# Cutting a convolution stage's bulk transfers into pieces issued between the blocks

## Chip, cores and metric

One core of a Trainium2 chip runs the whole program. The metric is device time in microseconds (us) for one execution, shown as the median of several executions.

## What is computed

The input x is 16 images of 64 x 64 pixels with 96 channels, float32. Layer 0, the part that matters here, is

```
x = x + L0_conv(gn(x))                    # gn: group norm over 32 groups of 3 channels
# L0_conv, by image and channel:
xu = upsample_rfft(x)                     # twice the rows and columns, band-limited
h  = xu @ W1.T + b1                       # 96 -> 384 channels
h  = coef0 + coef1 * h + coef2 * h * h    # by hidden channel
h  = h @ W2.T + b2                        # 384 -> 96 channels
out = lowpass_rfft(h)[::2, ::2]           # back to 64 x 64
```

Layer 1 (attention in the Fourier domain over the 4096 pixels of an image, then a quantised feed-forward part) reads the result. The change doesn't touch it.

## The kernel before, in words

The program runs four stages one after the other: `conv_layer` (layer 0, its result goes to the DRAM tensor `t1`), `attention_rows`, `attention_columns`, `finish`. Between the first two a barrier stands (L153 of the program): the second starts when the convolution's last store has landed.

**Tiling of the convolution.** Images go in 8 pairs (p), image b = 0 or 1 of a pair; n = 2p + b. The resampled grid is 96 x 96, worked through in NB = 24 blocks of 4 rows each (i = 0 to 23). TensorE does for each block: `widen` (three float32r products of 97 x 128 by 384, for three chunks of hidden channels), `narrow` of the block before (36 small matmul instructions, in the trace's count), in even blocks `columns_up` for a block ahead, and one "fill" that uses the spare PSUM bank: `rows_down` of the image before in blocks 6 to 11 (six steps f, of 512 columns), `columns_down` of this image from block 12 on (twelve steps x, the last two fall in block 23 and in block 1 of the next image). In odd blocks 1 to 19 of an image with b = 1, `rows_up` for the next pair is added (80 matmul instructions a block, fewer in the last). ScalarE computes `lin`, VectorE the product `s`, the sum `v` (`keep_narrow`, L719; it counts the semaphore `v_free` up once a block), the copy `u` of a down step (L730), and the `residual` sums (L738; each counts `r_free` up). GpSimd splits the normalised values in a high and a low part (`split`), and, in images with b = 0, copies the x of the next pair from `xl` to `xc` in channel order, one sixteenth a block, from block REORDER_AT = 6 on (`by_channel`, L359). VectorE takes group statistics of these from block 8 on (L667).

**Transfers.** SP alone issues DMAs, in the order that is written out in `image` (L304): at the start of an image with b = 0 the whole `xl` of the next pair, 3 MB in one transfer (L259), as soon as GpSimd has freed the tile; then the last down step's `send` and `load_z` of the image before; then `store` (L276), which waits for all six residual sums and writes `res` to `t1` in two transfers of 768 KB, one for each half of the width; then the sends x = 0 and 1 of this image; then `load_res` (L266), which waits until those stores have landed and loads `res` with x again, two transfers of 768 KB; then for k = 1 to 5 `load_z(k-1)` and two sends each. A `send` (L284) takes one down step from `u` to the DRAM scratch `zt` (two transfers of 96 KB) and waits for VectorE's copy; `load_z` (L294) waits for two sends to land and brings 384 KB back, in runs of 384 bytes. There are four slots of `u`, so VectorE's copy of step x waits only for the send of step x - 4.

`all_images` (L243) unrolls the first and the last pair, and runs the six pairs between in a hardware loop of three turns, two pairs a turn.

Of the kernel before, what the change touches and what calls it, by code (L numbers as in the profile page):

```python
# [13 lines left out]
IMAGES, SIDE, C = 16, 64, 96  # L14
PAIRS = IMAGES // 2
ROW = SIDE * C
# [16 lines left out]
NB = GRID // RB  # L33
# [88 lines left out]
def conv_layer(nc, x, w, k, t1, zt, inv1, inv2):  # L122
# [10 lines left out]
    RW = SIDE // 2  # L133
    NR = RW * C // 512
    GN_STEPS = 10
    GN_AT = 3, 4
    REORDER_AT, STATS_AT = 6, 8
    DOWN_AT = {12 + x: x for x in range(ND - 2)} | {NB - 1: ND - 2, NB + 1: ND - 1}
    ROWS_AT = {6 + f: f for f in range(NR)}
    CROWS = 4 * RB  # L140
# [12 lines left out]
    with ctx:  # L153
# [15 lines left out]
        xl = sb("xl", [128, ROW])  # L169
# [13 lines left out]
        res = sb("res", [128, RW * C])  # L183
# [20 lines left out]
        begun = sem("begun")  # L204
# [5 lines left out]
        x_loaded = sem("x_loaded")  # L210
        xl_free = sem("xl_free")
        xc_ready, xc_free = sem("xc_ready"), sem("xc_free")
        res_loaded = sem("res_loaded")
        t1_stored = sem("t1_stored")
# [40 lines left out]

        @block.sync
        def _(sp):
            def load_x(p):
                sp.dma_start(xl[:, :], x_pair[bass.ds(p, 1), :, :].rearrange("o p n -> (o p) n")).then_inc(x_loaded, 16)  # L259

            def part(pairs, p, b, half):

                return pairs[bass.ds(p, 1), SIDE * b:SIDE * (b + 1), RW * C * half:RW * C * (half + 1)]\
                    .rearrange("o p n -> (o p) n")

            def load_res(p, b, first):  # L266

                if not first:
                    sp.wait_ge(t1_stored, 32 * (2 * p + b))

                sp.sem_inc(begun, 1)
                for half in range(2):
                    sp.dma_start(res[SIDE * half:SIDE * (half + 1), :], part(x_pair, p, b, half))\
                        .then_inc(res_loaded, 16)

            def store(p, b):  # L276

                sp.wait_ge(r_free, NR * (2 * p + b) + NR)

                sp.sem_inc(begun, 1)  # L280
                for half in range(2):
                    sp.dma_start(part(t1, p, b, half), res[SIDE * half:SIDE * (half + 1), :]).then_inc(t1_stored, 16)

            def send(p, b, x):  # L284

                n = 2 * p + b
                sp.wait_ge(d_free, ND * n + x + 1)

                sp.sem_inc(begun, 1)
                for rp in range(2):  # L290
                    at = RB * C * (2 * (x % 2) + rp)
                    sp.dma_start(zt[x // 2, :, at:at + RB * C], u[SIDE * rp:SIDE * (rp + 1), x % US, :])                        .then_inc(u_sent[x % US], 16)

            def load_z(p, b, k):  # L294

                n = 2 * p + b
                for x in (2 * k, 2 * k + 1):
                    sp.wait_ge(u_sent[x % US], 32 * (ND // US * n + x // US + 1))

                    sp.sem_inc(begun, 1)  # L300
                sp.dma_start(z[CROWS * k:CROWS * (k + 1), :].rearrange("p (w c) -> p w c", c=C),
                             zt[k, :, :].rearrange("w (p c) -> p w c", c=C)).then_inc(z_loaded, 16)

            def image(p, b, par, first, more):  # L304

                pp, pb_ = (p, 0) if b else (p - 1, 1)
                if b == 0 and more:
                    sp.wait_ge(xl_free, p + 1)

                    sp.sem_inc(begun, 1)  # L310
                    load_x(p + 1)
                if not first:
                    send(pp, pb_, ND - 1)
                    load_z(pp, pb_, ND // 2 - 1)
                    store(pp, pb_)
                for x in range(2):
                    send(p, b, x)
                load_res(p, b, first)
                for k in range(1, ND // 2):
                    load_z(p, b, k - 1)  # L320
                    for x in range(2 * k, min(2 * k + 2, ND - 1)):
                        send(p, b, x)

            load_x(0)
            for tile, source in PRE:
                sp.dma_start(full(tile), source).then_inc(loaded, 16)
            all_images(sp, image)
            send(PAIRS - 1, 1, ND - 1)
            load_z(PAIRS - 1, 1, ND // 2 - 1)
            store(PAIRS - 1, 1)  # L330
            sp.wait_ge(t1_stored, 32 * IMAGES)

        @block.gpsimd
        def _(pool):
            nc.gpsimd.memset(xn[C:C + 1, :, :], 1.0).then_inc(ones_set, 1)
            pool.wait_ge(ones_set, 1)
            for slot in range(XS):
                nc.gpsimd.tensor_copy(x_hi[C:C + 1, slot, :], xn[C:C + 1, slot % 2, :]).then_inc(ones_set, 1)
                pool.wait_ge(ones_set, 2 * slot + 2)
                nc.gpsimd.tensor_tensor(x_lo[C:C + 1, slot, :], xn[C:C + 1, slot % 2, :], xn[C:C + 1, slot % 2, :],  # L340
                                        ALU.subtract).then_inc(ones_set, 1)
                pool.wait_ge(ones_set, 2 * slot + 3)
            nc.gpsimd.memset(ones[:, :], 1.0).then_inc(ones_set, 1)
            pool.wait_ge(ones_set, 2 * XS + 2)
            nc.gpsimd.memset(minus_half[:, :], -0.5).then_inc(ones_set, 1)
            pool.sem_inc(x_taken, XS)
            pool.sem_inc(lo_ready, 2)
            pool.wait_ge(ones_set, 2 * XS + 3)

            def by_channel(p, part, first):  # L350

                if part == 0:
                    pool.wait_ge(x_loaded, 16 * p + 16)
                    if not first:
                        pool.wait_ge(xc_free, p)

                    pool.sem_inc(begun, 1)
                at = slice(XPART * part, XPART * (part + 1))
                nc.gpsimd.tensor_copy(xc[:, at, :], xl[:, :].rearrange("p (w c) -> p c w", c=C)[:, at, :])\  # L359
                    .then_inc(xc_ready, 1)  # L360
                if part == XPARTS - 1:
                    pool.wait_ge(xc_ready, XPARTS * p + XPARTS)
                    pool.sem_inc(xl_free, 1)

            def root(p, par):

                pool.wait_ge(gn, GN_STEPS * p + GN_STEPS - 2)
                nc.gpsimd.tensor_tensor(rstd[:, par, :], var_eps[:, :], minus_half[0:C, 0:2], ALU.pow).then_inc(gn_pow, 1)

            def split(n, i):  # L370

                g = NB * n + i
                pool.wait_ge(up_free, g + 1)
                pool.wait_ge(x_taken, g + 1)

                pool.sem_inc(begun, 1)
                nc.gpsimd.tensor_copy(x_hi[0:C, i % XS, :], xn[0:C, i % 2, :]).then_inc(hi_ready, 1)  # L377
                pool.wait_ge(hi_ready, g + 1)
                nc.gpsimd.tensor_tensor(x_lo[0:C, i % XS, :], xn[0:C, i % 2, :], x_hi[0:C, i % XS, :].bitcast(F32),  # L379
                                        ALU.subtract).then_inc(lo_ready, 1)  # L380

            def norm_root(n, inv, which):

                share = inv.shape[1] // IMAGES
                part = inv[:, bass.ds(share * n, share)]
                nc.gpsimd.tensor_tensor(part, part, minus_half[:, 0:share], ALU.pow).then_inc(bn_root, 1)
                pool.wait_ge(bn_root, 2 * n + which + 1)

            def image(p, b, par, first, more):

                n = 2 * p + b
                for i in range(NB):
                    split(n, i)
                    if b == 0 and more and 0 <= i - REORDER_AT < XPARTS:
                        by_channel(p + 1, i - REORDER_AT, False)
                    if b == 1 and more and i == GN_AT[1] + 3:
                        root(p + 1, 1 - par)
                    if i == 1:
                        norm_root(n, inv1, 0)
                    if i == 3:  # L400
                        norm_root(n, inv2, 1)

            for part in range(XPARTS):
                by_channel(0, part, True)
            root(0, 0)
            pool.wait_ge(bn_var, 2)
            all_images(pool, image)
# [240 lines left out]
        def _(dve):  # L648
# [83 lines left out]
            def residual(n, f):  # L732

                dve.wait_ge(r_full, NR * n + f + 1)
                if f == 0:
                    dve.wait_ge(res_loaded, 32 * n + 32)
                part = res[:, 512 * f:512 * (f + 1)]
                nc.vector.tensor_tensor(part, part, pe_[:, :], ALU.add).then_inc(r_free, 1)  # L738

# [1103 lines left out]
```

## Time and profile before

| | |
|---|---|
| median of 3 executions | 3735.73 us (3730.65 to 3738.62) |
| profiled execution, its own time | 3728.45 us |
| span of the profiled execution | 3726.4 us |
| mean granted TensorE clock | 0.941 of full speed |
| convolution stage | from 0 to about 2013 us |
| PE busy over the span | 3331.5 us (89%) |
| DVE, ACT, POOL busy | 2509.1 (67%), 2051.4 (55%), 1359.5 us (36%) |
| data moved | 389.24 MB, mean 104 GB/s |

PE is TensorE's matmul side, PEld its weight loads, DVE VectorE, ACT ScalarE, POOL GpSimd, SP the engine that issues the transfers (SPq its queue). Times in the rows are counted in us from the start of the span. "x2216" is a count. "issue" as the cause of an idle time means that the engine waited for nothing that the profile shows. The granted clock is a share of full speed, 1.00 or 0.50 at any moment (2.4 or 1.2 GHz). Queue q1 is SP's, q8 and q14 are the queues that carry instructions.

### The profile page before, as it was taken

To read this page: it belongs to the slowest core of one execution; us is meant where nothing else is said; L and a number is where in the kernel's file an instruction comes from. 1 tells how busy PE (TensorE), PEld (TensorE's weight loads), DVE (VectorE), ACT (ScalarE), POOL (GpSimd) and SP (SyncE) were. 2 spreads that over 40 slices of the span, in tenths; PEclk is the share of its full clock that TensorE was granted. 3 is DMA by queue.
4 is the path that set the end of the run, shared out by engine and by line. 5 is a ranking of instruction groups with operands and counts; after the bars stand their busy time and mean duration, and the time that the engine had idled before them with its cause. 6 is when DMAs were issued, how large, how long until landed. Compare 5 with 4: busy or idle time off the path is not lost. (4 is left out here: it accounts for less than half of the span.)

```text
span 3726.4 us, 101437 instructions
## 1 busy us (share of the span) xinstructions
PE 3331.5 (89%) x39256; PEld 2750.6 (74%) x39256; DVE 2509.1 (67%) x4518; ACT 2051.4 (55%) x3393; POOL 1359.5 (36%) x1402
## 2 busy tenths in 40 slices
PE   6999999999999999999995999969999976666665
PEld 5878888788888787888883777769999973333333
DVE  3645546455465464554553888858888868998997
ACT  3545554455555454554551555546777746666666
POOL 4424334234243342433331555400000006666665
PEclk9999999999999999999996999989999987878787
DMA  2434264335542543445445444465656547544441
GB/s 78 70 66 103 41 121 80 62 75 81 85 101 48 97 84 63 93 57 86 78 71 165 165 194 194 161 138 120 142 120 136 126 105 157 141 104 107 118 93 51
DMA packets 310928, 389.24 MB, mean 104 GB/s; under 512 B 182934, under 2 KB 274426, under 8 KB 305146
## 3 DMA queue, kind: packets, MB, share of 16 engines
q1 hardware_dynamic: 310522, 383.68, 46.3%
q8 instruction: 273, 4.47, 0.6%
q14 instruction: 133, 1.09, 0.1%
HBM read 220.04 MB, written 163.58 MB: 103 GB/s over the span
## 5 line engine op out<-in xcount | busy, mean ns | idle before, releaser
L611 ACT ACTIVATE c_lin<-c_ph,c_coef 128x384 f32<-128x384 f32 x1152 | 719.3, 668 | 648.3 <-PE c_ph L466 644.8
L710 DVE TENSOR_TENSOR c_s<-c_lin,c_ph 128x384 f32<-128x384 f32 x1152 | 638.4, 554 | 529.4 <-ACT c_lin L611 523.4
L480 PE MATMUL c_pv<-c_w,c_s 128*64 128x96 f32 x13824 | 662.7, 251 | 0.0
L480 PEld LDWEIGHTS c_pv<-c_w,c_s 128*64 128x64 f32 x13824 | 590.4, 138 | 97.2 <-issue 97.2
L377 POOL CAST c_x_hi<-c_xn 96x384 fp32r<-96x384 f32 x384 | 192.6, 502 | 1167.0 <-ACT c_xn L603 1165.7
L461 PE MATMUL c_ph<-c_x_hi,c_w_hi 97*128 97x384 f32 x1152 | 432.7, 376 | 9.7 <-issue 8.2
L603 ACT ACTIVATE c_xn<-c_px,c_shift,c_rstd 96x384 f32<-96x384 f32 x384 | 254.2, 662 | 282.2 <-PE c_px L449 281.1
L466 PE MATMUL c_ph<-c_x_lo,c_w_hi 97*128 97x384 f32 x1152 | 393.7, 342 | 7.3 <-issue 7.2
L379 POOL TENSOR_TENSOR c_x_lo<-c_xn,c_x_hi 96x384 fp32r<-96x384 f32 x384 | 385.6, 1004 | 30.8
L462 PE MATMUL c_ph<-c_x_hi,c_w_lo 97*128 97x384 f32 x1152 | 391.2, 340 | 0.0
L461 PEld LDWEIGHTS c_ph<-c_x_hi,c_w_hi 97*128 97x128 f32 x1152 | 219.0, 190 | 153.6 <-issue 128.8
L1753 DVE TENSOR_SCALAR f_z<-f_y,f_b1q 128x512 f16<-128x512 f16 x384 | 270.2, 756 | 21.7 <-ACT f_y L1681 11.1
L1244 PE MATMUL m_px<-fwd,m_a 128*96 128x128 f32 x2112 | 246.2, 274 | 29.7 <-DMA m_a<-rows 28.0
L1604 PE MATMUL f_po<-f_cols,f_row_back 128*128 128x384 f32 x256 | 140.4, 640 | 141.5 <-DVE f_t L1743 127.6
L730 DVE COPY c_u<-c_pe 128x384 f32<-128x384 f32 x192 | 107.1, 558 | 225.8 <-PE c_pe L493 218.1
L1244 PEld LDWEIGHTS m_px<-fwd,m_a 128*96 128x96 f32 x2112 | 235.0, 164 | 30.8 <-issue 28.6
L1256 PE MATMUL m_pw<-m_w,m_f 96*128 96x96 f32 x2112 | 247.0, 274 | 0.8 <-DVE m_f L1380 0.8
L1256 PEld LDWEIGHTS m_pw<-m_w,m_f 96*128 96x128 f32 x2112 | 242.1, 192 | 1.0 <-DVE m_f L1380 1.0
L493 PE MATMUL c_pe<-c_v,c_down_w 128*64 128x192 f32 x2304 | 229.5, 334 | 13.4 <-issue 12.2
L1547 POOL MEMSET f_ln_power<- 128x8 f32 x1 | 0.1, 110 | 632.4 <-POOLq L1135 632.4
L462 PEld LDWEIGHTS c_ph<-c_x_hi,c_w_lo 97*128 97x128 f32 x1152 | 220.4, 191 | 0.0
L466 PEld LDWEIGHTS c_ph<-c_x_lo,c_w_hi 97*128 97x128 f32 x1152 | 219.8, 191 | 0.6 <-POOL c_x_lo L379 0.6
(127 smaller groups left out, 6144.8 us busy)
## 6 DMA issues: line engine op xcount, KB each, us to landing
rows<-r_seg SPq DMA_DIRECT2D x64, 768.0 KB, 3.2
m_a<-rows SPq DMA_DIRECT2D x32, 1536.0 KB, 18.4
zt<-c_u SPq DMA_DIRECT2D x384, 96.0 KB, 3.3
c_z<-zt SPq DMA_DIRECT2D x96, 384.0 KB, 6.2
c_xl<-in_x SPq DMA_DIRECT2D x8, 3072.0 KB, 10.5
c_res<-in_x SPq DMA_DIRECT2D x32, 768.0 KB, 8.3
t<-c_res SPq DMA_DIRECT2D x32, 768.0 KB, 7.8
r_t<-t SPq DMA_DIRECT2D x32, 768.0 KB, 7.9
```

Source lines behind the costliest of these rows:

```text
L379: nc.gpsimd.tensor_tensor(x_lo[0:C, i % XS, :], xn[0:C, i % 2, :], x_hi[0:C, i % XS, :].bitcast(F32), ALU.subtract).then_inc(lo_ready, 1)
L461: nc.tensor.matmul(out, w1_hi[:, chunk], x_hi[:, i % XS, :], start=True, stop=False)
L462: nc.tensor.matmul(out, w1_lo[:, chunk], x_hi[:, i % XS, :], start=False, stop=False)
L466: nc.tensor.matmul(out, w1_hi[:, chunk], x_lo[:, i % XS, :], start=False, stop=True).then_inc(h_full, 1)
L480: last = nc.tensor.matmul(pv[SIDE * half:SIDE * (half + 1), i % 2, C * j:C * (j + 1)], s[:, i % 2, m, at:at + SIDE], w2[:, m, :], start=(m ...
L493: last = nc.tensor.matmul(pe_[SIDE * (r % 2):SIDE * (r % 2 + 1), to:to + 2 * C], down_w[:, n, :], v[:, at:at + 2, j, :], start=(j == GRID ...
L603: nc.scalar.activation(xn[0:C, i % 2, :], px[0:C, i % 2, 0:BN], ACT.Identity, bias=shift[:, par, b:b + 1], scale=rstd[:, par, b:b + 1]).th ...
L611: nc.scalar.activation(lin[:, m, :], ph[:, m, 0:BN], ACT.Identity, bias=coef[:, m, 1:2], scale=coef[:, m, 2:3]).then_inc(lin_ready, 1)
L710: nc.vector.tensor_tensor(s[:, i % 2, m, :], lin[:, m, :], ph[:, m, 0:BN], ALU.mult).then_inc(h_free, 1)
L1244: last = nc.tensor.matmul(px[0:C, u, bank, col:col + 128], a[:, image, slot(at + j), C * u:C * (u + 1)], fwd[:, at + j, :], start=True, st ...
L1256: last = nc.tensor.matmul(pw[:, j // 4, C * (j % 4):C * (j % 4 + 1)], f[:, t % 2, u, j, :, :], w2[:, u, :], start=(u == 0), stop=(u == U - 1))
L1753: ins = nc.vector.tensor_scalar(z1[:, i % 2, m, :], y1[:, i % 2, m, :], b1q[:, m:m + 1], 0.0, ALU.add, ALU.max)
```

## The change

The load of `xl` becomes four transfers of 768 KB (a quarter of each row). The first is issued where the whole one was; the others come after the last `load_z` of the image before, each behind a wait for a block count of `v_free` (2, 3 and 4 blocks of this image kept). `store` and `load_res` become three steps each, a step being two transfers of 256 KB (both halves, 1024 columns each). A step of the store waits for two more residual sums, not for all six; the steps of `load_res` stand after sends 0 and 1, after sends 2 and 3, and after sends 4 and 5. `REORDER_AT` goes from 6 to 7; `STATS_AT` stays 8. All counts of the semaphores are adapted. The very first load of x is in four transfers too, ahead of the loads of the constants.

```diff
-    REORDER_AT, STATS_AT = 6, 8
+    REORDER_AT, STATS_AT = 7, 8
+    XPIECES, RPIECES = 4, 3
+    STORE_F = NR // RPIECES
...
-            def load_x(p):
-                sp.dma_start(xl[:, :], x_pair[bass.ds(p, 1), :, :].rearrange("o p n -> (o p) n")).then_inc(x_loaded, 16)
+            def load_x(p, piece):
+                at = slice(ROW // XPIECES * piece, ROW // XPIECES * (piece + 1))
+                sp.dma_start(xl[:, at], x_pair[bass.ds(p, 1), :, at].rearrange("o p n -> (o p) n")).then_inc(x_loaded, 16)
...
+            def kept(half, piece):
+                return res[SIDE * half:SIDE * (half + 1), 512 * STORE_F * piece:512 * STORE_F * (piece + 1)]
+            def load_res(p, b, piece, first):
+                if piece == 0 and not first:
+                    sp.wait_ge(t1_stored, 32 * RPIECES * (2 * p + b))
+                    sp.sem_inc(begun, 1)
+                for half in range(2):
+                    sp.dma_start(kept(half, piece), part(x_pair, p, b, half, piece)).then_inc(res_loaded, 16)
+            def store(p, b, piece):
+                sp.wait_ge(r_free, NR * (2 * p + b) + STORE_F * (piece + 1))
                 sp.sem_inc(begun, 1)
                 for half in range(2):
-                    sp.dma_start(part(t1, p, b, half), res[SIDE * half:SIDE * (half + 1), :]).then_inc(t1_stored, 16)
+                    sp.dma_start(part(t1, p, b, half, piece), kept(half, piece)).then_inc(t1_stored, 16)
...
             def image(p, b, par, first, more):
                 pp, pb_ = (p, 0) if b else (p - 1, 1)
+                n = 2 * p + b
                 if b == 0 and more:
                     sp.wait_ge(xl_free, p + 1)
                     sp.sem_inc(begun, 1)
-                    load_x(p + 1)
+                    load_x(p + 1, 0)
                 if not first:
                     send(pp, pb_, ND - 1)
                     load_z(pp, pb_, ND // 2 - 1)
-                    store(pp, pb_)
+                if b == 0 and more:
+                    for piece in range(1, XPIECES):
+                        sp.wait_ge(v_free, NB * n + piece + 1)
+                        sp.sem_inc(begun, 1)
+                        load_x(p + 1, piece)
+                if not first:
+                    for piece in range(RPIECES):
+                        store(pp, pb_, piece)
                 for x in range(2):
                     send(p, b, x)
-                load_res(p, b, first)
+                load_res(p, b, 0, first)
                 for k in range(1, ND // 2):
                     load_z(p, b, k - 1)
                     for x in range(2 * k, min(2 * k + 2, ND - 1)):
                         send(p, b, x)
+                    if k < RPIECES:
+                        load_res(p, b, k, first)
...
-                    pool.wait_ge(x_loaded, 16 * p + 16)
+                    pool.wait_ge(x_loaded, 16 * XPIECES * (p + 1))
...
-                    dve.wait_ge(res_loaded, 32 * n + 32)
+                    dve.wait_ge(res_loaded, 32 * RPIECES * (n + 1))
```

## Rows read from the trace of the kernel before

**Rows 1.** Busy windows by image: stretch, its length, busy us by engine, clock, DMA share, GB/s.
```profile
301.10:411.26 110.16, 110.16 (x1456) 92.20 (x1454) 68.80 (x148) 57.94 (x96) 52.24 (x67) 1.00 0.48 87
...
169.42:301.10 131.68, 128.01 (x2216) 107.80 (x2210) 62.17 (x126) 66.63 (x116) 40.03 (x52) 0.97 0.42 74
411.26:539.87 128.61, 124.86 (x2216) 105.20 (x2210) 62.17 (x125) 66.82 (x116) 40.06 (x52) 1.00 0.43 78
...
sum 931.95, PE 894.55 PEld 753.78 DVE 435.21 ACT 467.33 POOL 280.53; mean PE 127.79 PEld 107.68 DVE 62.17 ACT 66.76 POOL 40.08
```

**Rows 2.** Waits of PE, 60 to 1990 us: total us, times, longest.
```profile
PE c_pe L493 <- issue: 12.2, 4, 3.3
...
PE c_px L439 <- issue: 9.7, 7, 2.1
...
PE c_ph L466 <- issue: 7.2, 3, 2.6
```

**Rows 3.** Windows of VectorE's L719 alone, block by block (two turn ends, others).
```profile
sum 22.05, DVE 0.90; mean DVE 0.45
...
531.22:535.55 4.33, 0.45 (x2) 1.00 0.53 117
...
244.10:256.29 12.19, 0.45 (x1) 0.72 0.72 107
...
261.83:268.05 6.22, 0.45 (x2) 1.00 0.14 34
```

**Rows 4.** Timeline of SP, 220 to 260 us: start, us, what.
```profile
224.38 1.13 SPq L282 DMA_DIRECT2D t<-c_res  x2
...
237.15 1.18 SPq L273 DMA_DIRECT2D c_res<-in_x  x2
238.75 0.31 SPq L301 DMA_DIRECT2D c_z<-zt  x1
```

**Rows 5.** Timeline of PE, around 249 us.
```profile
249.47 0.80 PE L493 MATMUL c_pe<-c_v,c_down_w 128*64 128x192 f32 x2 [3.15 <-issue]
```

**Rows 6.** DMA queues in 209:224, 235.9:246.3, 246.3:248 and 240:244: packets, MB, share.
```profile
q8 instruction: 2, 0.03, 0.9%
...
q1 hardware_dynamic: 501, 1.84, 84.0%
...
q8 instruction: 1, 0.02, 4.6%
...
q1 hardware_dynamic: 89, 0.90, 103.8%
```

**Rows 7.** DMA issues of the page: count, KB each, median us from issue to landing.
```profile
c_z<-zt SPq DMA_DIRECT2D x96, 384.0 KB, 6.2
c_xl<-in_x SPq DMA_DIRECT2D x8, 3072.0 KB, 10.5
...
t<-c_res SPq DMA_DIRECT2D x32, 768.0 KB, 7.8
...
out<-f_t SPq DMA_DIRECT2D x32, 768.0 KB, 3.6
...
cols<-m_q SPq DMA_DIRECT2D x32, 336.0 KB, 2.3
```

**Rows 8.** VectorE's L719 within 800:825, and POOL's timeline there.
```profile
L719 DVE TENSOR_TENSOR c_v<-c_pv,c_const_v x6: 451/454/458, 801.2 to 823.8; 128x288 f32<-128x288 f32 x6
...
806.72 0.87 POOL L359 COPY c_xc<-c_xl 128x384 f32<-128x384 f32 x1
810.53 0.50 POOL L377 CAST c_x_hi<-c_xn 96x384 fp32r<-96x384 f32 x1 [2.94 <-ACT c_xn L603]
```

**Rows 9.** The end of the stage, timeline of all engines.
```profile
2004.42 1.11 SPq L282 DMA_DIRECT2D t<-c_res  x2
2013.64 0.10 POOL L956 MEMSET r_ln_power<- 128x8 f32 x1 [48.13 <-POOLq L153]
```

**Rows 10.** The start of the program, timeline of all engines.
```profile
0.74 0.40 SPq L259 DMA_DIRECT2D c_xl<-in_x  x1
...
1.19 0.42 SPq L326 DMA_DIRECT2D c_up<-in_up  x1
...
14.10 0.94 DVE L651 CAST c_w_hi<-c_w 97x384 fp32r<-97x384 f32 x1 [14.10 <-DMA inv<-in_L_attn_bn_var]
```

More of the change, by code:

```diff
@@ L257, in _, with part @@
         def _(sp):
-            def load_x(p):
-                sp.dma_start(xl[:, :], x_pair[bass.ds(p, 1), :, :].rearrange("o p n -> (o p) n")).then_inc(x_loaded, 16)
[L261 to L269, printed above, removed]
+            def load_x(p, piece):
+                at = slice(ROW // XPIECES * piece, ROW // XPIECES * (piece + 1))
+                sp.dma_start(xl[:, at], x_pair[bass.ds(p, 1), :, at].rearrange("o p n -> (o p) n")).then_inc(x_loaded, 16)
+            def part(pairs, p, b, half, piece):
+                first = RW * C * half + 512 * STORE_F * piece
+                return pairs[bass.ds(p, 1), SIDE * b:SIDE * (b + 1), first:first + 512 * STORE_F].rearrange("o p n -> (o p) n")
+            def kept(half, piece):
[8 more added lines that the diff above has]
+                sp.wait_ge(r_free, NR * (2 * p + b) + STORE_F * (piece + 1))
                 sp.sem_inc(begun, 1)
                 for half in range(2):
[L273 to L281, printed above, removed]
-                    sp.dma_start(part(t1, p, b, half), res[SIDE * half:SIDE * (half + 1), :]).then_inc(t1_stored, 16)
+                    sp.dma_start(part(t1, p, b, half, piece), kept(half, piece)).then_inc(t1_stored, 16)
             def send(p, b, x):
@@ L322, in image @@
                         send(p, b, x)
-            load_x(0)
+                    if k < RPIECES:
+                        load_res(p, b, k, first)
+            for piece in range(XPIECES):
+                load_x(0, piece)
             for tile, source in PRE:
@@ L329, in _ @@
             load_z(PAIRS - 1, 1, ND // 2 - 1)
-            store(PAIRS - 1, 1)
-            sp.wait_ge(t1_stored, 32 * IMAGES)
+            for piece in range(RPIECES):
+                store(PAIRS - 1, 1, piece)
+            sp.wait_ge(t1_stored, 32 * RPIECES * IMAGES)
         @block.gpsimd
```

## The prediction

> **What bounds the kernel now.** I read the busy windows first, cut at the instruction that VectorE does once a block (L719), so that each window is one image [rows 1]. An image with b = 0 takes 110.16 us and PE is busy for 110.16 of them at clock 1.00: there TensorE is the bound and no transfer is felt. Images with b = 1 differ although their work is the same: 131.68 us in one, 128.61 in another, 931.95 us for the seven that have `rows_up` [rows 1]. In the mildest PE was busy 124.86 us at clock 1.00; that I take as the price of the work. The seven lose 931.95 - 7 x 124.86 = 57.9 us, partly as idle PE (931.95 - 894.55 = 37.4 us), partly because the clock falls to 0.50 behind an idle stretch (0.97 over the first image [rows 1]).
>
> Where do they lose it? The waits put PE's gaps on "issue": at L439 seven times, at L493 four times, at L466 three times, 9.7 + 12.2 + 7.2 = 29.1 us [rows 2]. One of each kind falls in every b = 1 image: the first around block 12, when the store has just been issued, the second around block 14, when `res` has just been loaded. The other 8.3 us of gaps lie at the end of a turn of the hardware loop: two blocks of 22.05 us together against 4.33 us for the same block elsewhere [rows 3], 22.05 - 8.66 = 13.4 us lost. Nothing is in the change for those. So 57.9 - 13.4 = **44.5 us** stand beside the bulk transfers.
>
> What does TensorE lack? Instructions. Queue q8 brings them, two packets in the quiet 15 us from 209 to 224 [rows 6]. Beside the load of `res` (issued at 237.15, `c_z` behind it at 238.75 [rows 4]) there is none from 235.9 to 246.3, while q1 moves 501 packets; one comes right after 246.3 [rows 6], and PE, idle for 3.15 us, goes on at 249.47 [rows 5]. That block takes 12.19 us at clock 0.72; a later one with the same kinds of work takes 6.22 [rows 3]. I read this so: a request for code that meets a long data transfer waits until what was queued ahead of it has drained, and TensorE runs out of code. How long is that? From 240 to 244 us q1 is full: 103.8% of 16 engines for 4 us [rows 6]; some 73 of its 89 packets are 12 KB rows of `res` (0.90 MB / 12288 B), so 1.038 x 16 x 4 / 73 = 0.91 us for one. 128 rows on 16 engines are 8 each, 7.3 us of blockage, and the same for the store.
>
> Here two rules of the Trainium skill speak against the change. "DMA: Bandwidth & Descriptors", section "Queues, rings and completion order", has each engine take turns between queue rows at packet granularity; by it a fetch would wait for one packet. "Runtime: NRT & Kernel Launch", section "Instruction fetch mechanics", calls the cost of crossing a 16 KiB code boundary mostly hidden. The trace disagrees with both so far: no q8 packet in 10.4 us, and a gap of 3.15 us [rows 5, 6].
>
> **The store in three.** Its steps are issued behind residual sums 2, 4 and 6, which lie in blocks 8, 10 and 12. Each blocks a third of the time: rows of 4 KB, 7.3 / 3 = 2.4 us. What can TensorE bear? A blockage of 7.3 us gives gaps of 9.7 / 7 = 1.4 us behind the store and 19.4 / 7 = 2.8 us behind the load [rows 2], so it bears about 4.5 to 5.9 us. 2.4 us is less, and I take this gap as gone, clock loss included. Shared out by the gaps, the store's part is 44.5 x 9.7 / 29.1 = **14.8 us**. Bounds: 0 (a blockage that doesn't depend on size) and 14.8.
>
> **The load of res in three.** Its part is 44.5 - 14.8 = 29.7 us. The first step blocks 2.4 us, but `load_z` follows 1.6 us behind it [rows 4] and takes 6.2 us to land [rows 7], in packets that also fill the queue. A fetch asked for in between may wait for both: 0.8 left of the one plus some 4 to 5 of the other, at the limit of what TensorE bears. So I don't take all of it: a gap of under 1 us in each image without the fall of the clock, a quarter of the part, 7.4 us, stays. Gain **22.3 us**, between 0 and 29.7. The second and third steps stand behind sends, blocks apart from each other; 2.4 us each is borne.
>
> **The load of x in four.** Beside the one 3 MB load TensorE has no gap (110.16 of 110.16 us [rows 1]), so shorter blockages there gain nothing. What it could cost: the last piece is issued when four blocks are kept, at 801.2 + 0.5 in the pair read, and GpSimd now wants x at 806.72, its slot one block later than before [rows 8]. One piece lands in 2.3 us at best (336 KB), in 10.5 at worst (the whole load) [rows 7], so at 804 to 812.3; nearest is 768 KB of equal kind, 3.6 to 7.8 [rows 7], so 805.3 to 809.5. Then GpSimd starts up to 2.8 us late (5.5 at worst). Its next duty is the split of the block after, at 810.53 [rows 8], which TensorE wants a block (over 4 us) later: hidden, **0**. With less cover every us would count seven times. `REORDER_AT` one later: GpSimd runs ahead, its first copy now ends at 806.72 + 0.87 = 807.6, while VectorE, which kept block 3 at 801.2, comes to the statistics of block 8 four blocks later, 4 x 110.16 / 24 = 18.4 us: 0.
>
> **SP's queue.** 8 x 3 more loads of x, 16 x 4 more of `res`, 16 x 4 more stores: 152 issues, each 0.4 to 0.6 us [rows 4, 10], about 76 us of an engine that mostly waits. Behind the new waits for blocks 2 to 4 stand only the stores, which start at block 8; behind a store step stands the next; behind a load step a `load_z` or send delayed by 1.1 us, and VectorE needs that `u` slot only four blocks later. 0.
>
> **The end of the stage.** The last store is issued at 2004.42, and the next stage starts at 2013.64 [rows 9]; no other work covers it. After the change only two transfers of 256 KB are left at that point. They land in 7.8 us at worst (as now), in 2.3 at best (336 KB); I take 3.6 (768 KB of `out` [rows 7]). Gain 7.8 - 3.6 = **4.2 us** (0 to 5.5).
>
> **The start.** Three more issues, 1.19 - 0.74 = 0.45 us each, stand ahead of the loads of constants, and VectorE's first work waits for the last of those at 14.10 [rows 10]: a cost of **1.35 us**, between 0 (the data engines, not the issues, set that time) and 1.35.
>
> **Sum.** 14.8 + 22.3 + 4.2 - 1.35 = 40.0 us. The profiled execution took 3728.45 us, so 3688.5 in its terms. It is 7.3 us below the median of the runs shown; the same gain off 3735.73 gives **3695.7 us**.
>
> **Rivals.**
> (a) `load_z` takes the place of `res`. The fetch around block 14 still waits for a queue that is full long enough, and nothing of 29.7 us is won. For it: `load_z` is issued 1.6 us behind, its packets are many and it lands in 6.2 us. Against: where `load_z` stands alone, later in the same image, PE has no gap. Gain 14.8 + 4.2 - 1.35 = 17.7: 3718.1 us. Chance 0.20.
> (b) The gaps don't come from the transfers' length. Fetches take turns with data packet by packet, and TensorE runs out at these places because `rows_up` in odd blocks uses code fastest. For it: only images with `rows_up` show gaps, b = 0 images have the same transfers and none [rows 1]. Against: the 10.4 us without a fetch, and its coming right as `res` has drained. Then only the ends count, 4.2 - 1.35 = 2.9: 3732.9 us, no change. The two rules of the Trainium skill above would make the time come out this way. Chance 0.10.
> (c) Slower: spreading catches more fetches. In place of two blockages there are six pieces in each b = 1 image, 42 in all, several of them in blocks 8 to 19 where code is used fastest. If each cost a pause long enough to drop the clock, the price is that of one gap, (57.9 - 13.4) / 14 = 3.2 us. From 14 such pauses, the present number, nothing is won; with 18, 18 x 3.2 = 57.6 against 44.5, it is 13.1 - 2.9 = 10.2 us slower: 3745.9 us. It decides only if TensorE can't bear 2.4 us, which the b = 1 images speak against. Chance 0.08.
>
> **How the numbers follow.** The forecast has 0.62. About 0.2% (7.5 us) is what a measurement of this kernel can tell from no change. Faster by more are the forecast and (a): 0.82; within it (b): 0.10; slower (c): 0.08. The range: at best both parts go whole and the end gives 5.5 with no cost at the start, 44.5 + 5.5 = 50 us, 3685.7; the runs' own scatter takes it to 3683. At the other end it takes in (a), to 3720. Left out are (b), (c) and the edges of the other cases, about 0.2.
>
> **What would show it.** Right: b = 1 images of 125 to 127 us except the two at a turn's end (131 to 133); waits on "issue" at L439 gone and at L493 and L466 under 1 us each; clock 1.00 there; q8 never silent for 10 us; b = 0 images still 110.16; some 5 us from the last store's issue to the next stage's first instruction instead of 9.2. Wrong: gaps at L439 or in b = 0 images that stay or are new; GpSimd waiting for `xl` within the loop and PE behind it; a q8 silence with only small packets in q1 (then (a)); gaps at unchanged size beside 2.4 us pieces (then (b)).

## The result, and the profile after

The changed kernel takes 3680.43 us (median of 6; 3677.5 to 3687.03) against 3737.18 for the kernel before beside it: ratio 0.9852, 95% interval 0.9835 to 0.9869. It is faster, as forecast, but by 56.8 us where 40.0 were forecast, and 2.6 us under the lower end of the range. The profiled execution took 3678.62 us (span 3676.7), 49.7 us of span less than before. The medians below leave out two executions in a slow state, of 4008 us (wide_6k) and 5528 us (rows_12k_spread).

Busy windows of the changed kernel, one b = 0 image and the seven with b = 1 (columns as in [rows 1]):

```profile
292.80:402.96 110.16, 110.16 (x1455) 92.20 (x1454) 68.80 (x147) 57.94 (x96) 52.29 (x67) 1.00 0.51 95
```

```profile
168.40:292.80 124.40, 124.40 (x2216) 105.11 (x2210) 62.10 (x125) 66.61 (x116) 40.02 (x52) 1.00 0.42 72
...
637.52:768.91 131.39, 126.45 (x2216) 106.91 (x2210) 62.07 (x125) 66.82 (x116) 40.08 (x52) 0.97 0.40 69
...
sum 888.66, PE 875.98 PEld 739.64 DVE 434.64 ACT 466.72 POOL 280.52; mean PE 125.14 PEld 105.66 DVE 62.09 ACT 66.67 POOL 40.07
```

The b = 0 images are untouched. The seven others take 888.66 us in place of 931.95, 43.3 less. The first of them shows the price of the work without any stall: 124.40 us, not the 124.86 that I took from [rows 1]; that "mildest" image of before was itself disturbed. Against 7 x 124.40 = 870.8 the kernel before lost 61.1 us, the changed one loses 17.9, of which some 13.5 at the two turns of the loop.

PE's waits in 60 to 1990 us:

```profile
PE c_ph L481 <- issue: 9.3, 2, 4.9
...
PE c_pe L513 <- issue: 2.9, 2, 1.5
...
PE c_ph L486 <- issue: 0.4, 1, 0.4
```

The gaps in front of `rows_up` (9.7 us in seven, [rows 2]) are gone; L513 and L486, which answer to L493 and L466, have 3.3 us in three instead of 19.4 in seven. The first line is the two turns of the loop, which nobody touched.

SP's timeline in the first b = 1 image, and the end of the stage on all engines:

```profile
200.98 23.06 SPq L289 DMA_DIRECT2D t<-c_res  x6
...
235.38 1.18 SPq L281 DMA_DIRECT2D c_res<-in_x  x2
236.94 0.31 SPq L308 DMA_DIRECT2D c_z<-zt  x1
...
246.52 1.25 SPq L281 DMA_DIRECT2D c_res<-in_x  x2
```

```profile
1960.04 1.10 SPq L289 DMA_DIRECT2D t<-c_res  x2
1964.14 0.10 POOL L976 MEMSET r_ln_power<- 128x8 f32 x1 [42.95 <-POOLq L155]
```

The store's three steps stretch over 23 us. From the last store to the next stage it is 4.10 us, against 9.22 [rows 9]. At the start, VectorE's first work begins at 14.18 instead of 14.10 [rows 10], 0.08 us later with three more issues ahead of the constants:

```profile
14.18 1.05 DVE L671 CAST c_w_hi<-c_w 97x384 fp32r<-97x384 f32 x1 [14.18 <-DMA inv<-in_L_attn_bn_var]
```

Over the profiles of all runs it begins at 14.0 to 14.5 us with x whole and at 14.2 to 14.8 with x in four, so a cost of the issues is at most some tenths of a us.

GpSimd now waits for x inside a pair, for 1.16 us, and nobody behind it does, as forecast:

```profile
786.81 0.87 POOL L379 COPY c_xc<-c_xl 128x384 f32<-128x384 f32 x1 [1.16 <-DMA c_xl<-in_x]
```

### The profile page after: what moved, and what is told of

The parts are those of the page before. It is cut to its first block and busy times, and to the rows that moved or that the text cites. A ratio compares the mean times of both kernels' runs of the same rounds, so it can differ in the third digit from the quotient of the medians.

```text
span 3676.7 us, 101881 instructions
## 1 busy us (share of the span) xinstructions
PE 3307.1 (90%) x39256; PEld 2730.9 (74%) x39256; DVE 2509.9 (68%) x4518; ACT 2049.0 (56%) x3393; POOL 1361.5 (37%) x1402
## 5 line engine op out<-in xcount | busy, mean ns | idle before, releaser
L486 PE MATMUL c_ph<-c_x_lo,c_w_hi 97*128 97x384 f32 x1152 | 391.1, 339 | 0.5 <-issue 0.4
L1264 PE MATMUL m_px<-fwd,m_a 128*96 128x128 f32 x2112 | 246.9, 275 | 29.4 <-DMA m_a<-rows 27.9
L1264 PEld LDWEIGHTS m_px<-fwd,m_a 128*96 128x96 f32 x2112 | 235.8, 165 | 30.4 <-issue 28.5
L750 DVE COPY c_u<-c_pe 128x384 f32<-128x384 f32 x192 | 107.1, 558 | 198.9 <-PE c_pe L513 189.9
L513 PE MATMUL c_pe<-c_v,c_down_w 128*64 128x192 f32 x2304 | 226.3, 331 | 4.0 <-issue 2.9
L1659 PEld LDWEIGHTS f_pn<-f_w,f_h 128*128 128x128 fp8e5 x1536 | 94.5, 113 | 170.7 <-issue 165.7
```

The lines of the kernel that those rows point to most:

```text
L486: nc.tensor.matmul(out, w1_hi[:, chunk], x_lo[:, i % XS, :], start=False, stop=True).then_inc(h_full, 1)
L513: last = nc.tensor.matmul(pe_[SIDE * (r % 2):SIDE * (r % 2 + 1), to:to + 2 * C], down_w[:, n, :], v[:, at:at + 2, j, :], start=(j == GRID ...
L1264: last = nc.tensor.matmul(px[0:C, u, bank, col:col + 128], a[:, image, slot(at + j), C * u:C * (u + 1)], fwd[:, at + j, :], start=True, st ...
```

## The experiments

The theory of the forecast is called Q below: a request for code waits until all data queued ahead of it has drained, so a long burst starves TensorE. P says that it waits for a few row packets, so their length counts; T, that it waits for one transfer's share on its data engine (there are 16, and the rows of a transfer are shared out among them); N, that the size of a transfer counts. All kernels compute the whole reference. Totals of the seven b = 1 images, and the loss over them by block, are worked out from the starts of VectorE's once-a-block instruction, against the intervals of an undisturbed image (6.2 us from block 12 and from block 14). Medians of the kernel before, run beside these kernels, were 3729.4 to 3732.3 us.

| kernel | median us | ratio to before (95%) | b = 1 total | lost at 12 | at 14, 15 | at 16 to 18 |
|---|---|---|---|---|---|---|
| before | | | 931.95 | 14.4 | 33.0 | 0 |
| changed | 3680.4 | 0.9852 (0.9835 to 0.9869) | 888.7 | 0 | 4.5 | 0 |
| store_only | 3708.9 | 0.9928 (0.9907 to 0.9949) | 919.1 | 0 | 33.8 | 0 |
| res_only | 3700.0 | 0.9901 (0.9880 to 0.9922) | 909.6 | 12.6 | 8.9 | 3.5 |
| x_only | 3739.5 | 1.0018 (1.0001 to 1.0034) | 936.4 | 13.9 | 37.4 | 0 |
| same_place | 3688.6 | 0.9871 (0.9847 to 0.9894) | 896.4 | 0 | 0 | 12.0 |
| wide_4k | 3738.1 | 1.0016 (0.9998 to 1.0035) | 933.3 | 12.4 | 35.7 | 0 |
| wide_6k | 3729.4 | 1.0003 (0.9985 to 1.0020) | 935.2 | 13.4 | 35.9 | 0 |
| rows_12k_spread | 3710.8 | 0.9952 (0.9931 to 0.9973) | 914.1 | 12.3 | 14.8 | 2.7 |
| rows_12k_same | 3712.4 | 0.9947 (0.9928 to 0.9967) | 915.5 | 0 | 27.7 | 2.8 |
| two_same | 3694.7 | 0.9895 (0.9874 to 0.9915) | 903.0 | 0 | 9.7 | 10.6 |
| mixed_4k | 3692.1 | 0.9887 (0.9864 to 0.9910) | 896.3 | 0 | 8.4 | 3.6 |
| x_whole | 3678.7 | 0.9851 (0.9829 to 0.9873) | 895.1 | 0 | 10.2 | 0 |
| six_steps | 3673.4 | 0.9842 (0.9820 to 0.9864) | 888.5 | 0 | 3.1 | 0 |

**Each part by itself.** store_only:

```diff
 # the change, with load_x and load_res whole again
-    REORDER_AT, STATS_AT = 7, 8
-    XPIECES, RPIECES = 4, 3
+    REORDER_AT, STATS_AT = 6, 8
+    XPIECES, RPIECES = 1, 3
...
-                    if k < RPIECES:
-                        load_res(p, b, k, first)
```

> The kernel before with only the store in three steps; x and res are loaded whole. Theory Q (a request for code waits until the data queued ahead of it has drained, so the length of one burst sets TensorE's gap): the idle stretch around block 12 of the b = 1 images is gone, the one around block 14 behind the whole load of res stays; the b = 1 images get shorter by 1 to 4 us each, 15 us in all, and the end of the stage by 5.2 us (as in the changed kernel's trace): 20 us of the 57. Rival R (gaps come from rows_up using code fast, wherever data is): both gaps stay, only the 5 us of the end are won.

Measured 3708.9 us, 20.5 less than before beside it. Its PE waits:

```profile
PE c_pe L514 <- issue: 13.0, 4, 3.4
PE c_ph L482 <- issue: 9.2, 2, 4.8
PE c_ph L487 <- issue: 6.6, 3, 2.3
```

The gaps at `rows_up` have left the list, the other seven are as large as in [rows 2]. res_only does the mirror image:

```diff
 # the change, with load_x and store whole again
-    REORDER_AT, STATS_AT = 7, 8
-    XPIECES, RPIECES = 4, 3
+    REORDER_AT, STATS_AT = 6, 8
+    XPIECES, RPIECES = 1, 3
...
-                    for piece in range(RPIECES):
-                        store(pp, pb_, piece)
+                    store(pp, pb_)
```

> The kernel before with only the load of res in three steps behind sends 1, 3 and 5. Theory Q: the gap around block 14 goes or is under 1.5 us, the gap around block 12 stays; b = 1 images shorter by 2 to 6 us each, 28 us in all, nothing at the end of the stage. Rival Z (load_z stands in for res, the queue is as full as before): under 5 us. If store_only and res_only together give less than the change, something else of it gives the rest.

3700.0 us, 29.4 less. Now the gaps in front of `rows_up` (L459 here) stay:

```profile
PE c_px L459 <- issue: 12.0, 7, 3.0
...
PE c_pe L513 <- issue: 5.3, 4, 2.2
```

20.5 + 29.4 = 49.9 us, the whole of the change: in as_after it was 50.2. The parts add up and act on one stall each. x_only:

```diff
 # the change, with load_res and store whole again
-                    for piece in range(RPIECES):
-                        store(pp, pb_, piece)
+                    store(pp, pb_)
...
-                    if k < RPIECES:
-                        load_res(p, b, k, first)
```

> The kernel before with only the load of x in four and the reorder one block later. The forecast had it at a cost of 1.35 us at the start. Theory Q applied to the start: the 3 MB load issued at 24 us stands ahead of TensorE's first request for code, which came at 33.6 us and comes at 31.5 in the changed kernel; so block 0 starts 1 us earlier, nothing within the images: 1 us faster, within noise. Rival P (three more issues ahead of the constants are felt): 1.35 us slower. Rival L (the 3 MB load also costs something in the pairs): more than 5 us faster.

It gave 10 us more in the medians, the interval just off 1. wide_4k below, which turned out to be the kernel before in all its transfers, lies as high, so I don't call this a cost. What it rules out is L (that the 3 MB load costs something inside the pairs), and with x_whole (undoing x alone in the change) the same from the other side:

```diff
-    REORDER_AT, STATS_AT = 7, 8
-    XPIECES, RPIECES = 4, 3
+    REORDER_AT, STATS_AT = 6, 8
+    XPIECES, RPIECES = 1, 3
```

> The changed kernel with x loaded whole and the reorder back at block 6. After x_only (0.2% slower than before at most) all theories expect no change from the changed kernel: 3678 to 3686 us. If it is over 4 us slower, the pieces of x matter beside the others; if over 4 us faster, they cost.

3678.7 us. The pieces of x are worth nothing that can be measured.

**Spreading or cutting?** same_place cuts everything and spreads nothing (against the kernel before; the store's wait for all six sums stays):

```diff
-                    load_x(p + 1)
+                    for piece in range(XPIECES):
+                        load_x(p + 1, piece)
...
-                load_res(p, b, first)
+                for piece in range(RPIECES):
+                    load_res(p, b, piece, first)
...
                 sp.wait_ge(r_free, NR * (2 * p + b) + NR)
```

> All pieces of the change (4 of x, 3 x 2 of the store, 3 x 2 of res) issued back to back where the whole transfers stood. Theory Q (length of the burst): the gaps at blocks 12 and 14 stay about as in the kernel before, the time within 8 us of it. Rival K (packet size: with 4 KB rows in place of 12 KB a request for code gets its turn sooner, by turns between queues): gaps gone, some 40 us faster without any spreading.

3688.6 us: **Q falls**. With the burst as long as before, the losses at blocks 12 and 14 are nil. SP issues six loads of `res` at one go, and in the middle of the burst, with q1 at 94.6% of 16 engines, a packet of code gets through, which it did not do in 10.4 us before [rows 6] (timeline of SP, then the queues in 237.2:243.5):

```profile
236.07 3.73 SPq L281 DMA_DIRECT2D c_res<-in_x  x6
239.99 0.44 SPq L308 DMA_DIRECT2D c_z<-zt  x1
```

```profile
q1 hardware_dynamic: 436, 1.46, 94.6%
q8 instruction: 1, 0.02, 1.3%
```

But TensorE is not free of gaps. 12.0 us, which the kernel before does not lose there, are lost at blocks 16 to 18, beside `load_z` (PE's waits; then the queues in 728:733.5, in front of a gap that ends at 737.03, with no q8):

```profile
PE c_px L453 <- issue: 6.8, 5, 1.7
```

```profile
DMA packets 1105, 0.49 MB, mean 88 GB/s; under 512 B 1038, under 2 KB 1105, under 8 KB 1105
```

What spreading adds on top is 3688.6 - 3680.2 = 8.4 us (medians of runs beside two different sets of the kernel before). 4.0 of these are the end of the stage: the six stores are issued only when all sums are there, and from the first of them to the next stage it is 8.1 us, against 4.1.

wide_4k and wide_6k were to keep the transfers and shorten the rows:

```diff
-                    sp.dma_start(res[SIDE * half:SIDE * (half + 1), :], part(x_pair, p, b, half))
+                    sp.dma_start(res[SIDE * half:SIDE * (half + 1), :].rearrange("p (j n) -> p j n", j=3),
+                                 part(x_pair, p, b, half).rearrange("p (j n) -> p j n", j=3))
```

> The kernel before with its number, size, place and order of transfers as they were; only the runs of the store and of the load of res are named as 3 x 4 KB in place of 12 KB a row. Theory P (new, after the pieces at the old places won most of the time: a request for code gets its turn between packets of data, so what counts is how long one packet is): the packets shown are 4 KB, the gaps at blocks 12 and 14 are gone, some 37 to 43 us faster than before, with no transfer split. Theory N (what counts is the size of a transfer, 256 KB against 768 KB, by something that happens at its end): both gaps stay, no change in time.

> As wide_4k with runs of 6 KB. Theory P: each packet takes about 0.5 us in place of 0.9 and 0.25; gaps between those two kernels' or none, 25 to 43 us faster. Theory N: no change.

Both show the packets of the kernel before, to the piece (this is wide_4k):

```profile
DMA packets 310928, 389.24 MB, mean 104 GB/s; under 512 B 182934, under 2 KB 274426, under 8 KB 305146
```

The runs were joined again, so neither theory was tried; what they give is the noise between two kernels alike, 0.16% and 0.03%. rows_12k_spread keeps 12 KB rows and spreads them:

```diff
-                load_res(p, b, first)
+                load_res(p, b, 0, first)
...
+                    if k < 4:
+                        load_res(p, b, k, first)
# a step: 16 of the 64 rows of each half
```

> The kernel before with the load of res in four steps behind sends 1, 3, 5 and 7, cut across the partitions: 16 rows of 12 KB for each half, two packets an engine a step. The store stays whole. Theory Q (the forecast's: length of the burst): blockage 1.8 us a step, the gap at block 14 gone, as fast as res_only, 25 to 30 us faster. Theory P: packets are as long as before, but only two to an engine, so a request waits for less than two of them: then also no large gap. Theory P with a price by packet (each request meets one packet of 0.9 us in each of its turns): gaps as before where a step meets a request, b = 1 images over 127 us. The time that tells: under 3 us a b = 1 image over 124.4 at block 14 for Q.

The loss at 14 and 15 falls from 33.0 to 14.8, and 18 (by the ratio) to 20 us (by the medians) are won, not the 25 to 30 of Q, though at block 14 the 2.1 us an image are under the 3 named for Q. Spreading helps with long rows too, less than with short rows (8.9 us lost in res_only). rows_12k_same is its twin at the old place, for the store and the load:

```diff
-                for half in range(2):
-                    sp.dma_start(res[SIDE * half:SIDE * (half + 1), :], part(x_pair, p, b, half))
+                for step in range(3):
+                    for half in range(2):
+                        at = (0, 16, 32, 64)
+                        sp.dma_start(res[SIDE * half + at[step]:SIDE * half + at[step + 1], :], ...)
```

> Store and load of res in six transfers each, back to back at the old places as in same_place, but cut across the partitions (16, 16 and 32 rows), so that each row stays one packet of 12 KB; x whole. The two trials before this with 4 and 6 KB runs named in one transfer kept packets of 12 KB in the trace and the time of the kernel before, so they decided nothing. Theory P (a request for code waits for some four packets of each engine that are already on their way, whatever their transfer; 4 x 0.95 us with 12 KB rows, 4 x 0.25 with 4 KB): gaps at blocks 12 and 14 as before, b = 1 images 925 to 937 us in all, 3720 to 3740 us. Theory N (the size of a transfer counts): gaps gone, 890 to 900 us in all, 3685 to 3692 us, as same_place.

Neither came out. The store's loss is gone with 12 KB rows (against P), the load's is 27.7 of 33.0 us (against N). Here b = 0 images lose too, 3.1 us over the seven. Its PE waits:

```profile
PE c_pe L500 <- issue: 12.0, 7, 3.3
PE c_ph L468 <- issue: 8.6, 2, 4.4
PE c_ph L473 <- issue: 4.9, 3, 1.7
```

two_same is same_place with `RPIECES = 2`, rows of 6 KB:

> As same_place with two pieces of 6 KB rows in place of three of 4 KB, back to back at the old places. Theory P: a request waits 4 x 0.48 = 1.9 us longer than in quiet, between 1.2 (4 KB) and 4.2 (12 KB); little beyond what TensorE bears: b = 1 images 895 to 908 us in all, 3687 to 3700 us. Theory N: transfers of 384 KB, a time between 3688 and 3730 too, so this run sizes the effect and does not decide.

3694.7 us and 903.0 in the b = 1 images, between 12 KB and 4 KB as P sizes it. mixed_4k loads `res` in 4 KB rows, but eight of them to an engine in one transfer:

```diff
+                        sp.dma_start(to[:, 0:3:2, :], whole[:, 0:3:2, :]).then_inc(res_loaded, 16)
# piece 1 as before, piece 2 left to the line above
```

> As same_place, but the load of res comes in two transfers a half: the first and the last 4 KB of each row together (512 KB, eight packets an engine), then the middle (256 KB). Theory P for loads (length of the row packet): the stretch around block 14 as in same_place, no loss there, 894 to 899 us for the b = 1 images, 3684 to 3692 us. Theory T (a request waits for one transfer's share on its engine: here 8 x 0.25 = 2 us, as in two_same with 4 x 0.48): a loss at block 14 as in two_same, some 8 us over the seven images, 900 to 906 us, 3692 to 3699 us. If the packets don't come out as 4 KB it decides nothing.

The total is P's (896.3 us), the median (3692.1) lies where both ranges meet. The place speaks against P: it had no loss at block 14, and 8.4 us are lost at blocks 14 and 15, T's 8. The total came out as P's only because blocks 16 to 18 lose 3.6 us where same_place loses 12.0. PE's waits, and q1 from 241.1 to 243.5 in the first b = 1 image, just ahead of the late packet of code (none of its packets is under 2 KB but 16 of 4 bytes, so no `load_z` is in it):

```profile
PE c_pe L516 <- issue: 4.7, 4, 1.6
...
PE c_ph L489 <- issue: 1.8, 3, 0.7
```

```profile
q1 hardware_dynamic: 146, 0.53, 101.0%
```

So with the same 4 KB rows the number in one transfer matters for the load.

How long did a request wait? TensorE's requests come each 256 of its matmul and weight-load records. Counting these in the trace gives when one was due, and the packet on q8 when it was served; in quiet stretches the difference is -0.3 to 0.9 us. In the first b = 1 image the request that meets the store waited 4.8 us before, 1.9 in same_place, 1.8 in rows_12k_same, 2.3 in two_same, 1.5 in the changed kernel. T puts one transfer's share of an engine into that wait. With four rows to an engine before (64 rows on 16 engines) that is 4 x 0.88 = 3.5 us, 4 x 0.22 in same_place, 1 or 2 x 0.87 in rows_12k_same, 4 x 0.38 in two_same and 4 x 0.26 in the changed kernel, by the mean times of the row packets in these stretches; what is left over is 0.1 to 1.3 us each time. So for the store T fits all five to about 1 us, in this one image and after the fact. For the load of `res` the waits were 4.4 before, 4.0 in rows_12k_same, 3.3 in two_same, 2.3 in mixed_4k, 0 in same_place. T has 1 to 2 us for the second, so it doesn't fit there. P doesn't fit the last two, which have the same rows of 4 KB, nor `load_z`, whose rows of 384 bytes are the shortest of all and keep requests waiting long enough for gaps. What sets the wait beside a load stays open.

**Where TensorE can bear it.** res_late_whole moves the whole load and changes nothing else:

```diff
-                load_res(p, b, first)
...
+                    if k == 4:
+                        load_res(p, b, first)
```

> The kernel before with the load of res whole, two transfers of 768 KB in 12 KB rows, moved from behind send 1 to behind send 9 (blocks 20 and 21, where rows_up is over). The store stays whole where it was. If the forecast's rival (b) is right in its second half (TensorE runs out only where rows_up uses code fast), the loss at block 14 goes, 28 us, and none comes at blocks 21 to 23, or under 1 us an image: 3700 to 3706 us. If a 12 KB load starves TensorE anywhere: 3725 to 3735 us.

3723.3 us: only 8 are won. The loss at block 14 goes (33.0 to 1.9), but the b = 0 images lose 3.7 us, block 0 of the others 6.4, and the two turns of the loop, 13.5 before, lose 25.6 and 4.5 behind them. I read the larger loss at the turn so: the load and the `load_z` queued behind it (q1 at 107.1% in 764:771.2) hold up the code that the turn asks for (timeline of PE):

```profile
774.91 0.68 PE L462 MATMUL c_ph<-c_x_hi,c_w_hi 97*128 97x384 f32 x1 [10.12 <-issue]
```

10.12 us of gap, twice what the turns cost before. So blocks that use code fast are one place where TensorE starves, the turn another. res_double_b0 asks the reverse, a longer burst where code is used slowly:

```diff
+                if b == 0:
+                    for half in range(2):
+                        sp.dma_start(spare[SIDE * half:SIDE * (half + 1), :], ...).then_inc(spare_loaded, 16)
```

> The kernel before with 768 KB more (6 KB rows, into a spare tile that nobody reads) loaded right behind res in the images with b = 0: some 11 us of full queue in place of 7.3 where no rows_up runs. By length of the burst (theory Q): a request waits until it has drained, over the 7 to 8 us that TensorE bears at the slower use of code, so b = 0 images get gaps and take 112 to 116 us. By a bounded wait (P or T): still 110.16 us, time as before.

The b = 0 images keep their 110.2 us (this one holds the doubled load of the second pair):

```profile
304.22:414.40 110.18, 110.18 (x1496) 92.23 (x1494) 67.19 (x143) 58.08 (x97) 52.36 (x66) 1.00 0.48 80
```

That speaks against Q a second time. The median came out 13 us above before (1.0025, 1.0005 to 1.0046), which neither side expected; the profiled execution was 16.2 us under that median (3727.9), so its trace can't show where they lie, and it stays open.

**Smaller steps.** six_steps is the change with `RPIECES = 6`, six_steps_x_whole the same with x whole:

> The changed kernel with six steps of 2 KB rows for the store (one after each residual sum) and for the load of res (after sends 1, 3, 5, 7, 9 and the last). Theory P: a request waits under 1 us for them, so what gaps the changed kernel still has at blocks 12 to 18 come from load_z and stay: 0 to 5 us faster than the changed kernel, another 0.5 us of it at the end of the stage. Theory Q (length of a burst): the same. A version that may beat the changed kernel: 3675 to 3682 us.

> six_steps with x loaded whole and the reorder back at block 6: the smallest version with 2 KB rows. All theories: as six_steps, 3670 to 3680 us; the whole load of x may delay a request for code at the start of a b = 0 image, but TensorE bears it there.

3673.4 and 3677.8 us (ratios 0.9842 and 0.9845). The changed kernel itself was run twice more, as as_after and as as_after_again, and six_steps once more beside the second of them:

> The changed kernel again, beside these on the same chip: 3677 to 3687 us, some 1.4% below the kernel before. All theories agree.

> six_steps once more beside the changed kernel, on one chip. If the 7 us between them in two different calls are the kernel's and not the chip's: 3670 to 3677 us, the changed kernel over 4 us slower. If they were the chip's: both within 3 us.

> The changed kernel beside six_steps: 3677 to 3684 us. The waits on issue in its blocks 14 to 18 differ from one execution to the next by up to 9 us over the seven images with b = 1 (888.7 and 895.1 us in the two profiles so far).

as_after 3680.2 us, as_after_again 3679.5 and six_steps_again 3675.6, ratios 0.9856 (0.9828 to 0.9883) and 0.9838 (0.9811 to 0.9866). Medians 3.9 us apart, under the 4 that I had named, the intervals overlap: six steps are perhaps 0.1% faster, and that is not shown. These two profiles have b = 1 images of 889.9 us in six steps and of 895.0 in three, but the first profile of the changed kernel had 888.7, so the profiles don't separate the two either (windows of six_steps_again and of as_after_again):

```profile
sum 889.85, PE 877.86 PEld 741.30 DVE 434.57 ACT 466.70 POOL 280.50; mean PE 125.41 PEld 105.90 DVE 62.08 ACT 66.67 POOL 40.07
```

```profile
sum 894.98, PE 879.00 PEld 741.73 DVE 434.96 ACT 468.42 POOL 281.36; mean PE 125.57 PEld 105.96 DVE 62.14 ACT 66.92 POOL 40.19
```

## Why the prediction was wrong where it was

**What bounds the kernel.** Right in place and kind: TensorE short of code beside the store and beside the load of `res`. Shown by store_only and res_only, each of which takes away one of the two stalls and leaves the other.

**The mechanism.** Wrong in the step "waits until what was queued ahead of it has drained". The same bytes in one burst, in transfers of 256 KB with 4 KB rows, cost nothing at blocks 12 and 14. The wait is bounded by something smaller than the burst. The 10.4 us without a packet of code, which I took as its measure, were for the most part time in which none was due: requests come 256 records apart, and this one waited 4.4 us. Here I had set the rule of the Trainium skill ("DMA: Bandwidth & Descriptors", section "Queues, rings and completion order") against the trace, and read its packet as one row of data. That page of the Trainium skill says that an engine "drains a whole packet (≈9-17 descriptors typical, spec ceiling ≤64) from one row's ring before switching": a turn may hold many rows. Read so, the trace of same_place agrees with taking turns, and the store's waits of 4.8 and 1.9 us are one transfer's share and about 1 us more. Rival (b) drew the wrong price from the same misreading: a packet of code does get through in the middle of a burst. That the change works by shortening what lies in one turn fits the store; for the load it is argued, not shown.

**Store, 14.8 us.** Measured 14.4 lost at block 12 before and none after. The number was right by luck, as the reason was wrong: its steps needn't have been spread.

**Load of res, 22.3 us.** Lost at blocks 14 and 15: 33.0 before, 4.5 in the first profile after, 10.2 and 10.5 in as_after (with block 18) and as_after_again. So the gain was 28.5 us in the profile beside the result, 6.2 more than the term, and 22.8 and 22.5 in the two later ones, where it held. The part kept back for `load_z` (7.4 us) was too large in the first and a little small in the others. That the remainder stands beside `load_z` is seen where a gap is left (PE at 1191.20 with 1.47 us; the queues in 1184:1187.8 hold 970 packets under 512 B of 1020, and no q8):

```profile
1191.20 0.55 PE L513 MATMUL c_pe<-c_v,c_down_w 128*64 128x192 f32 x4 [1.47 <-issue]
```

```profile
DMA packets 1020, 0.52 MB, mean 138 GB/s; under 512 B 970, under 2 KB 987, under 8 KB 1020
```

**The base, 124.86 us.** Too high by 0.46, 3.2 us over seven images: the mildest of disturbed windows is not an undisturbed one. Both parts together gave 43.3 us where 14.8 + 22.3 = 37.1 were taken.

**End, 4.2 us, and start, -1.35 us.** Measured 9.22 - 4.10 = 5.1 and, for the constants, 0.08, so the cost at the start failed. Block 0 started 1.0 us earlier; over the profiles of all kernels it starts anywhere from 63.4 to 67.1 us, so I give that to no cause.

**Sum.** 43.3 + 5.1 + 1.0 = 49.4 of the 49.7 us of span, 9.7 more than forecast: 6.2 in the images, 0.9 at the end, 2.4 at the start, 0.2 unplaced.

**From profile to median.** Here lie the other 7.1 us, and it is the step that put the result outside the range: the 49.7 us of span are within the 50 that the range had at best. I took "the same gain" off the median; but the kernel before scatters over 16 us in its first six executions (3728.11 to 3744.2), the changed one over 9.5, and its profiled execution was 8.7 us below its median, the changed one's 1.8. I read it so: a stall that depends on what a request meets varies from one execution to the next, and the profile of before showed less of it than the median holds. Some of it is the chance of few executions: where more of the kernel before ran beside the changed one, the difference of medians was 50.2 and 52.7 us, still 10 more than forecast.

**Rivals.** (a) would have lost all of the second part and did not, but what is left at block 14 stands beside `load_z`, as it said, and its "against", that `load_z` alone leaves no gap, fell in same_place. (c) asked for gaps beside short pieces; there are almost none. The sign "q8 never silent for 10 us" failed without harm, as requests can lie that far apart. That x and SP's 152 more issues cost nothing held.

## What to carry to other kernels

Look for the queue that carries instructions before you call an idle TensorE with "issue" an accident: where code is used fast, a bulk transfer of 768 KB with rows of 12 KB beside it costs TensorE more than the bytes suggest, and cutting it, in place, into transfers of 256 KB with rows of 4 KB won four fifths of the gain here. Short rows alone are no cure: 512 KB in 4 KB rows, and 384 KB in rows of 384 bytes, still left gaps. Moving such a transfer whole is worth little, as it then meets the next place where code is needed, such as the turn of a loop. Take the price of undisturbed work from a run that has none of the stall, and don't carry a gain from one profile over to the median of a kernel whose executions scatter by 16 us.

## What the runs showed of the hardware

- Code for TensorE comes ahead by little: in the first b = 1 image it ran dry 256 records after the last request was due, and went on some 3.1 us after the late packet started (246.36, then 249.47 [rows 5]). "Runtime: NRT & Kernel Launch" of the Trainium skill, section "Instruction fetch mechanics", speaks of two lines of 16 KiB, which agrees with that; that crossing one is mostly hidden holds in the b = 0 images of before (110.16 of 110.16 us busy) and not beside the bursts. The same section of the Trainium skill says that a taken branch out of that window breaks the prefetch. The trace agrees as far as it goes: the two turns of the loop lose 5 to 8 us each in every profile but that of res_late_whole, where they lose 13.
- Beside a store, a request waited about as long as one transfer's share on an engine and up to 1.3 us more (1.5 to 4.8 us in all). Beside a load, rows of 12 KB in small transfers still kept it waiting 4.0 us, and rows of 4 KB 2.3 us with eight to an engine in a transfer and none with four. Why loads differ stays open.
